# TensorE's products of ones ahead of its jump over the repeated code, and VectorE's jump moved into chunk 3

**Profile.** How to read it: one execution, slowest core, us unless ns; L and a number is a source line. 1 busy time by engine, 2 the same in 40 slices (tenths; PEclk the granted TensorE clock), 3 DMA queues, 4 the chain that set the end, 5 groups by cost and what they waited for, 6 DMA issues and landing times.

```text
span 217.5 us, 2725 instructions; the slowest of 8 cores (214.4 to 217.5 us)
## 1 busy us (share of the span) xinstructions
PE 205.5 (94%) x1026; PEld 123.8 (57%) x1026; DVE 144.2 (66%) x223; ACT 110.2 (51%) x114; POOL 66.9 (31%) x43
## 2 busy tenths in 40 slices
PE   0699999999999999999999999999999999999992
PEld 0488887644444444444444444479777888875451
DVE  0276569727685484497492884998996346599882
ACT  2267565379586558586574618731410041088710
POOL 0199999022454254253262033040001001020000
PEclk9999999999999999999999999999999999999998
DMA  5999998708999989259068179930000201541074
GB/s 64 327 309 332 313 331 270 206 17 249 304 273 303 345 321 242 88 153 257 29 174 215 47 209 196 198 79 20 3 0 0 96 0 14 192 75 24 3 241 147
DMA packets 11265, 36.25 MB, mean 167 GB/s; under 512 B 1392, under 2 KB 1904, under 8 KB 11248
## 3 DMA queue, kind: packets, MB, share of 16 engines
q1 hardware_dynamic: 9360, 30.19, 45.5%
q0 software_dynamic: 1600, 5.31, 10.4%
q10 hardware_dynamic: 288, 0.52, 1.1%
HBM read 33.66 MB, written 2.36 MB: 166 GB/s over the span
## 4 chain that ended last, share of the span: by engine, by line
PE 90%; DVE 5%; issue 3%; POOL 0%; POOLq 0%
PE h_ps L608 38%; PE h_ps L610 12%; PE h_ps L702 7%; PE side L587 5%; PE h_ps L790 5%; PE side L809 3%; DVE weight_q L1510 2%; PE h_ps L686 2%; PE h_ps L912 2%; PE side L610 2%; PE h_ps L687 2%; PE side L592 2%; PE h_ps L627 2%; DVE q L1287 1%; DVE h_own L1285 1%
## 5 line engine op out<-in xcount | busy, mean ns | idle before, releaser
L608 PE MATMUL h_ps<-w,x 128*128 128x512 f16 x384 | 86.8, 379 | 0.0
L608 PEld LDWEIGHTS h_ps<-w,x 128*128 128x128 f16 x384 | 37.0, 98 | 45.2 <-issue 1.4
L1194 DVE TENSOR_REDUCE tok_max<-h_ps 128x1 f32<-128x1024 f32 x29 | 34.8, 1219 | 24.5 <-PE h_ps L627 19.9
L964 ACT ACTIVATE sq<-x 128x2048 bf16<-128x2048 f16 x12 | 22.9, 1906 | 21.0 <-DVE sq_sum L1200 21.0
L481 POOL TENSOR_SCALAR w<-w_land 128x1024 f16<-128x1024 f32 x8 | 25.4, 3195 | 9.1 <-DMA w_land<-in_W 9.1
L610 PE MATMUL h_ps<-w_hi,x_hi 128*128 128x512 f32 x112 | 28.2, 395 | 0.0
L956 ACT ACTIVATE x<-x_land 128x1024 f16<-128x1024 f32 x24 | 24.0, 1046 | 4.9 <-DMA x_land<-in_x_t 4.9
L503 POOL DMA_INDIRECT b_packed<-b_rows,packed_rows x10 | 10.0, 998 | 48.7 <-PE h_ps L627 41.6
L610 PEld LDWEIGHTS h_ps<-w_hi,x_hi 128*128 128x128 f32 x112 | 20.8, 188 | 4.8 <-issue 0.6
L1199 DVE TENSOR_TENSOR sq<-sq 128x1024 bf16<-128x1024 bf16 x16 | 17.6, 1100 | 5.9 <-ACT sq L964 5.9
L513 POOL TENSOR_TENSOR w_sq_sum<-w_sq_sum,w_sq 128x1152 bf16<-128x1152 bf16 x7 | 16.6, 2374 | 0.2
(11 more groups left out here) (206 smaller groups left out, 267.3 us busy)
## 6 DMA issues: line engine op xcount, KB each, us to landing
x_land<-in_x_t SPq DMA_DIRECT2D x31, 512.0 KB, 7.6
weight_f<-in_weight SPq DMA_DIRECT2D x8, 512.0 KB, 15.5
w_land<-in_W SPq DMA_DIRECT2D x7, 512.0 KB, 12.3
res<-in_bias SPq DMA_DIRECT2D x4, 512.0 KB, 4.7
res<-in_x_rows POOLq DMA_DIRECT2D x4, 512.0 KB, 7.7
out<-res SPq DMA_DIRECT2D x7, 256.0 KB, 3.2
a_land<-in_A SPq DMA_DIRECT2D x1, 512.0 KB, 16.6
b_land<-in_B SPq DMA_DIRECT2D x1, 512.0 KB, 18.8
```

What stands on the lines that cost most here:

```text
L608: nc.tensor.matmul(ps[:, hs], x_16[:, c % 2, k, tok(j)], w_16[:, k, hs], start=k == 0, stop=False)
L964: nc.scalar.activation(sq[:, :, :], rounded_x, ACT.Square).then_inc(squared, 1)
L1194: nc.vector.tensor_reduce(tok_max[:, n:n + 1], h, AX.X, ALU.max, apply_absolute_value=True).then_inc(screened, 1)
```

**Starting point.**

- median of 3 runs: 219.04 us
- profiled execution, its own time: 219.79 us
- its span, slowest core (of 214.4 to 217.5): 217.5 us
- TensorE (PE) busy: 205.5 us, 94%
- VectorE (DVE) busy: 144.2 us, 66%
- ScalarE (ACT) busy: 110.2 us, 51%
- chain that ended last: PE 90%, DVE 5%, issue 3%
- granted TensorE clock, by core: 0.996 to 1.000

**Reference program.**

```python
# x: (32, 128, 1024) f32; W, weight: (1024, 1024); A: (8, 16, 1024); Bm: (8, 1024, 16)
H = einsum('btd,od->bto', x, W)
xa = einsum('btd,brd->btr', x, A[adapter_idx])
delta = einsum('btr,bor->bto', xa, Bm[adapter_idx]) * scalings[adapter_idx][:, None, None]
h = H + delta
h_scale = max|h| / (448 * 0.8)                      # over all 32 sequences
w_scale = max(max|h|, max|weight|) / (448 * 0.8)
out = x + einsum('bsd,od->bso', fp8_qdq(h, h_scale), fp8_qdq(weight, w_scale)) + bias
```

**Patch.** TensorE's wait for `ones_ready` and the 34 products stand ahead of `rerun_laid_out(pe, "pe")`, where they stood behind it. VectorE's repeated code becomes the body of a function that is called in the loop over the chunks, behind the screen of sequence 1 of chunk 3, so that VectorE's jump over it is taken there and not at the start. The repeated code itself is the same.

```diff
+RERUN_BEHIND = (3, 1)
...
+            pe.wait_ge(ones_ready, 1)
+            for _ in range(UNUSED_PRODUCTS):
+                nc.tensor.matmul(side[:, 0:2 * P], ones_bf[:, :], ones[:, :].bitcast(bf16), start=True, stop=True)
+
             with rerun_laid_out(pe, "pe"):
                 for r in range(BATCH):
                     exact(r)
...
                 turn_q(0, 1)
                 products2(1)
-
-            pe.wait_ge(ones_ready, 1)
-            for _ in range(UNUSED_PRODUCTS):
-                nc.tensor.matmul(side[:, 0:2 * P], ones_bf[:, :], ones[:, :].bitcast(bf16), start=True, stop=True)
 
             pe.wait_ge(x_first_ready, 1)
...
-            steps.update(sem=dve_step_again, made=0)
-            with rerun_laid_out(dve, "dve"):
-                dve.wait_ge(a_hi_ready, 2)
...
-                outputs_of(1)
-            steps.update(sem=dve_step, made=0)
-
             dve.wait_ge(ones_set, 1)
             nc.vector.tensor_copy(ones_bf[:, :], ones[:, :]).then_inc(ones_ready, 1)
...
+            def lay_out_rerun():
+                made = steps["made"]
+                steps.update(sem=dve_step_again, made=0)
+                with rerun_laid_out(dve, "dve"):
+                    dve.wait_ge(a_hi_ready, 2)
...
+                    outputs_of(1)
+                steps.update(sem=dve_step, made=made)
+
             for c in range(CHUNKS):
...
+                    if (c, j) == RERUN_BEHIND:
+                        lay_out_rerun()
                     for task in BETWEEN.get((c, j), ()):
```

More of the change, by code:

```diff
@@ L1373, in _ @@
                                         ALU.mult, ALU.add).then_inc(packed_rows_ready, 1)
+            def lay_out_rerun():
[3 more added lines that the diff above has]
+                    dve.wait_ge(a_hi_ready, 2)
+                    nc.vector.tensor_tensor(a_lo, a_land[:, :, :], a_hi.bitcast(f32), ALU.subtract).then_inc(a_lo_ready, 1)
+                    dve.wait_ge(b_hi_ready, 2)
+                    nc.vector.tensor_tensor(b_lo[:, :], b_land[:, :], b_hi[:, :].bitcast(f32),
+                                            ALU.subtract).then_inc(b_lo_ready, 1)
+                    for r in range(BATCH):
+                        dve.wait_ge(every_hi, r + 1)
+                        nc.vector.tensor_tensor(cand_lo[:, :, :].rearrange("p k t -> p (k t)"), h_ps[EVERY_TURN % HBUFS][:, :],
+                                                cand_hi[:, :, :].rearrange("p k t -> p (k t)").bitcast(f32),
+                                                ALU.subtract).then_inc(every_lo, 1)
+                        dve.wait_ge(every_ax, r + 1)
+                        nc.vector.tensor_scalar(cand_xa[:, :], side[:, 0:P], sel[:, r:r + 1], None,
+                                                ALU.mult).then_inc(every_scaled, 1)
+                        dve.wait_ge(every_scaled, r + 1)
+                        nc.vector.tensor_copy(cand_xa_hi[:, :], cand_xa[:, :]).then_inc(every_xa_hi, 1)
+                        dve.wait_ge(every_xa_hi, r + 1)
+                        nc.vector.tensor_tensor(cand_xa_lo[:, :], cand_xa[:, :], cand_xa_hi[:, :].bitcast(f32),
+                                                ALU.subtract).then_inc(every_xa_lo, 1)
+                        dve.wait_ge(every_h, r + 1)
+                        if r in own_of:
+                            then(nc.vector.tensor_copy(h_own[:, own_of[r], :], h_ps[CAND_TURN % HBUFS][:, :]))
+                        nc.vector.tensor_reduce(all_max[:, r:r + 1], h_ps[CAND_TURN % HBUFS][:, :], AX.X, ALU.max,
+                                                apply_absolute_value=True).then_inc(every_max, 1)
+                    dve.wait_ge(every_max, BATCH)
+                    nc.vector.tensor_reduce(all_col[:, :], all_max[:, :], AX.X, ALU.max).then_inc(every_col_ready, 1)
+                    dve.wait_ge(every_col_turned, 1)
+                    then(nc.vector.tensor_reduce(every_peak[:, :], side[:, HALF:HALF + P], AX.X, ALU.max))
+                    then(nc.vector.tensor_tensor(amax[:, :], amax[:, :], every_peak[:, :], ALU.max))
+                    scales(1)
+                    quantise_h(0, 1)
+                    quantise_h(1, 1)
+                    for k in range(KT):
+                        round_on_grid(k, weight_f[:, k, :], weight_q[:, k, :], wide_magic_ready, wide_rounded, wide_quantised)
+                    quantise_h(2, 1)
+                    quantise_h(3, 1)
+                    outputs_of(1)
+                steps.update(sem=dve_step, made=made)
```

**Effect.** Run time went up by 0.86%.

The changed kernel takes 221.18 us (median of 10 runs, 220.41 to 221.99), against 219.53 us for the kernel before in 10 runs beside it (218.75 to 220.00). The ratio is 1.0086, 95% interval 1.0063 to 1.0108: slower by about 0.9%.

The account below looks back on a forecast made before the run. TensorE was taken to set the time, at 90% of the chain that ended last. Half speed (1.7 us lost) less the earlier start (0.9) gave 0.8; with 0.3 for VectorE's jump, 219.04 + 0.8 + 0.3 made about 220.1 us, range 218.0 to 221.7.

Parts of the forecast that it names:

- About 5 us for TensorE's jump behind the ones: Start of the kernel: ones end near 6.7 us, then TensorE jumps for 5 us, so work resumes near 11.7 us.
- The start 0.9 us earlier: Start of real products on TensorE: near 11.7 us instead of near 12.6 us, a gain of 0.9 us.
- Half speed costs 1.7 us: First real products after TensorE's idle time: 3.4 us at half speed does 1.7 us of work and loses 1.7 us.
- 0.3 us for VectorE's jump in chunk 3: Before chunk 3's screens: a 5 us jump overruns 2.70 us idle by 2.3 us; 0.3 us of TensorE waiting allowed.
- The cap of 0.96 us on any gain: Early real work: w_hi 2 is ready at 15.86 us, used from 16.82, so an earlier start gains at most 0.96 us.
- The way to a faster kernel that the prediction feared: TensorE's late jump takes 3 us or less, or leaves the clock high: whole 0.96 us gained, 218.1 us; faster given 0.27.
- the starting value, 219.04 us: Time of the kernel before, to which the prediction added its terms of 0.8 and 0.3 us.

**Why the forecast of a slower kernel was right, and where its sum was off.**

**The main cause.** The change leaves TensorE idle for 3.5 to 5.4 us between its products of ones and its first real product, and its clock falls to 1.2 GHz in that time (on one core just behind it); 3 to 6 us of the first real work then run at half speed, which costs 2.2 us as the mean of the 8 cores. On core 3 the clock fell at about 10.9 us and rose at 17.7 us, and the first six real products took 2.90 us instead of 1.64. That the idle time does this, and not the jump itself, was shown with a kernel that has no jump on TensorE but waits idle for the same time: 221.00 us, ratio 1.0071, with the same fallen clock. With more products of ones in place of that idle time the clock stayed at full speed and the kernel took 220.48 us, though real work began 0.85 us later than before. With VectorE's jump moved and TensorE's ones left in place the time was 219.62 us, ratio 0.9989. The Trainium skill states in "TensorE: Matmul & The Clock Gate", section "Part 1: The HAM clock gate", that the slow clock is the default and activity releases it. The traces agree, with 1.2 GHz after 5.40 us of idleness and 2.4 GHz again under work.

**About 5 us for TensorE's jump behind the ones: right.** The prediction read VectorE's wait of about 5 us as a jump, put the same behind the ones, and expected real work at 11.7 us. The idle time was 4.5 us as the mean of the cores, and the first real product came at 11.88 us. The Trainium skill, in "Runtime: NRT & Kernel Launch", section "Instruction fetch mechanics", states that a taken branch out of the fetched window makes the engine wait for a load of the target's code. The traces show the wait (3.5 to 5.4 us, released by nothing that they record), not the load that ends it. Without the jump TensorE idled for 1.2 to 3.1 us only, and until its operands came.

**The start 0.9 us earlier: mis-sized.** This was taken from core 3, where the first real product came at 12.62 us before. That core's jump had landed later than the others' (7.25 us, against 5.3 to 6.5). On core 3 itself the start did come 0.74 us earlier, but the mean of the cores was 11.67 us before and 11.88 after, so as a whole the start did not gain, but lost 0.2 us.

**Half speed costs 1.7 us: the mechanism right, the size too small.** The prediction took the length of the first slow stretch on core 3, 3.4 us. But that stretch was one of the short ones: by core the first products ran slowly for 3.2 to 5.3 us before the change, 4.3 as a mean. After the idle time 3.1 to 5.9 us of real work were slow, 4.7 as a mean, and the delay grew from 0.2 us at the first real product to 2.4 at the sixteenth, so the term is 2.2 us. Of the 2.4 us some 0.3 to 0.5 comes back, since TensorE no longer waits for W and A in chunk 0, as it did by 0.3 us on average before. VectorE's first maximum over the second weight, in chunk 4, moved by 2.0 us, from 97.12 to 99.12, and its last operation by 2.1 us.

**0.3 us for VectorE's jump in chunk 3: wrong.** A 5 us jump was expected to overrun an idle time of 2.70 us. That idle time is 2.69 us after the change and is still ended by TensorE, and with this move alone the kernel took 219.62 us, ratio 0.9989. The jump there fits into about 2.7 us or runs ahead of the engine's queued work; the trace doesn't tell which.

**The cap of 0.96 us on any gain: too generous.** Without TensorE's jump, real work began at 8.95 us, 2.7 us earlier than before, and the time did not fall (219.54 us, ratio 0.9996, 0.9961 to 1.0030). The slack was read from the third piece of w_hi; the pieces behind it and A came so late that only 0.1 us of the lead was left in chunk 4. The way to a faster kernel that the prediction feared, by 0.96 us, did not exist.

So the forecast of +1.1 us stands against a measured 1.65 us, or 1.9 by the ratio, with a gain that wasn't there (0.9), a later start (0.2), a stall that wasn't there (0.3), and a slow stretch valued 0.5 us too low. These errors partly cancel, and with the waits that came back they give 2.0 us; the 0.1 to 0.4 us between that and the time isn't accounted for. That 220.1 us came within 1.1 us of 221.18 is therefore in part luck, and 0.5 us of that distance is the starting value, 219.04 us from 3 runs against 219.53 from 10. On core 3 the last products of the second layer begin 2.44 us later (214.65 against 212.21 us), while the profiled span grew by 1.0 only; the part behind the last output was shorter in that execution. Spans of single executions are too coarse for such a sum.

**What to carry to other kernels.**

Products that only keep TensorE awake should stand directly ahead of the real work. Here a jump or an idle wait of 3.2 to 5.4 us between them threw their effect away on all cores and cost about 2.2 us. And they should not hold the real work back: without any of them, real work began 2.7 us earlier at half speed, and the kernel was at the same point in chunk 4 (97.09 against 97.12 us). Before moving up the start of a load-bound stage, look at the last operand to arrive in it, not at the first ones: an engine that starts 2.7 us earlier may finish at the same time.

**What was not expected of the hardware.**

- The slow stretch differs much by core: at the very start of the kernel before it lasted 3.2 to 5.3 us, and after the idle time 3.1 to 5.9 us of real work. One core's stretch is a poor price for it.
- A jump whose landing costs TensorE 3.5 to 5.4 us at the start cost VectorE nothing that can be seen in chunk 3.
